# Expert weights from DRAM tile by tile, and activations kept on chip

## What was changed

A DRAM buffer holds each expert's gate, up and down weights side by side (768 floats for each of 128 partitions). During grouped attention, SyncE copies the weights into it from the inputs, DRAM to DRAM, in 96 transfers. In the sparse experts' loop SyncE reads the expert number and fetches that expert's 384 KB into one of four buffers, three steps ahead; the row tiles have four buffers where they had two. The split engines read the fetched buffer at a fixed place. The transposed activations stay on chip from the first stage to the linear stage; there only the row-major activations are reloaded, by GpSimd, which splits all four batches at the stage's start. Before the sparse experts, the semaphores of route and shared expert are cleared and freed, followed by a barrier of all engines. The core of the diff:

```diff
-        self.xT_kept = dram("xT_kept", [P, C, T], F32)
-
-        self.xs, self.ys = dram("expert_rows", [(STEPS + 2) * XT, QD], F32), dram("expert_out", [STEPS * XT, QD], F32)
+
+        self.w_rows = dram("expert_weights", [E, P, EW], F32)
+
+        self.xs, self.ys = dram("expert_rows", [(STEPS + UNROLL) * XT, QD], F32), dram("expert_out", [STEPS * XT, QD], F32)
...
+            nc.clear_and_free_semaphores(nc.allocated_since(before))
+            nc.all_engine_barrier()
...
-        xT = [sb(mem, f"lin_xT_{s}", [P, C, T], F32R) for s in ("hi", "lo")]
+        xT = self.xT
...
-                for i, (_, place, src) in enumerate(batch_parts(0)):
-                    sp.dma_start(place, src).then_inc(x_in[0][i], 16)
...
+                def load_x(b):
+                    _, place, src = rows_of(b)
+                    pool.dma_start(place, src).then_inc(x_in[b % 2], 16)
+
+                for b in range(2):
+                    load_x(b)
...
+                split_x(0)
+                load_x(2)
+                split_x(1)
+                load_x(3)
+                split_x(2)
+                split_x(3)
...
-                for i, (part, place, _) in enumerate(batch_parts(0)):
-                    act.wait_ge(x_in[0][i], 16)
-                    nc.scalar.activation(part[0], place, ACT.Copy).then_inc(x_hi, 1)
...
-                for i, (part, place, _) in enumerate(batch_parts(0)):
-                    dve.wait_ge(x_hi, SPLIT + i + 1)
-                    nc.vector.tensor_tensor(part[1], place, part[0].bitcast(F32), ALU.subtract).then_inc(x_lo, 1)
...
+                for e in range(E):
+                    for a, name in enumerate(("weg", "weu")):
+                        dst = self.w_rows[e, :, a * C * I:(a + 1) * C * I].rearrange("p (c i) -> p c i", c=C)
+                        sp.dma_start(dst, ins[name][e].rearrange("(c p) i -> p c i", p=P)).then_inc(packed, 16)
+                    sp.dma_start(self.w_rows[e, :, 2 * C * I:EW], ins["wed"][e]).then_inc(packed, 16)
                 sp.wait_ge(cleared, 16 * blank.shape[0])
+                sp.wait_ge(packed, 16 * 3 * E)
...
-                pool.dma_start(self.xT_kept, x2T[:, :, :]).then_inc(kept, 16)
...
-                part = E // 4
-                for e in range(0, E, part):
-                    for a, name in enumerate(("weg", "weu")):
-                        dst = self.wgu[:, a, e:e + part, :].rearrange("p e (c i) -> p (e c) i", c=C)
-                        sp.dma_start(dst, ins[name][e:e + part].rearrange("e (c p) i -> p (e c) i", p=P)).then_inc(self.w_in, 16)
-                    sp.dma_start(self.wd[:, e:e + part, :], ins["wed"][e:e + part].rearrange("e i n -> i e n")).then_inc(self.w_in, 16)
...
-        rows = sb(mem, "ex_rows", [P, V, XH, QD], F32)
+        rows = sb(mem, "ex_rows", [P, U, XH, QD], F32)
+
+        fetched = sb(mem, "ex_fetched", [P, U, EW], F32)
...
+                def fetch(e, u):
+                    sp.dma_start(fetched[:, u % U, :], self.w_rows[bass.ds(e, 1)].rearrange("e p n -> p (e n)")).then_inc(w_in[u % U], 16)
+
+                first = experts(mybir.EngineType.SP, 0, FETCH, 1)
+                for u in range(U):
+                    sp.dma_start(rows[:, u, :, :], by_tile[u]).then_inc(row_in[u], 16)
+                for u in range(FETCH):
+                    fetch(first[u], u)
...
+                    e = experts(mybir.EngineType.SP, it, U, FETCH + 1)
                     for u in range(U):
                         v = u % V
                         sp.wait_ge(*x_ps.now(it, u + 1))
-                        sp.dma_start(rows[:, v, :, :], by_tile[bass.ds(it * U + (V + u), 1)].rearrange("n p h d -> p (n h) d")).then_inc(row_in[v].sem, 16)
+                        sp.dma_start(rows[:, u, :, :], by_tile[bass.ds(it * U + (U + u), 1)].rearrange("n p h d -> p (n h) d")).then_inc(row_in[u], 16)
+
+                        sp.wait_ge(*(w_lo.now(it, u) if u else w_lo.before(it, U)))
+                        sp.wait_ge(*d_lo.now(it, u + 1))
+                        fetch(e[u], u + FETCH)
...
-                        nc.scalar.activation(w[0][:, v, :].rearrange("p (a n) -> p a n", a=2), gate_up(e[u + 1]), ACT.Copy).then_inc(w_hi.sem, 1)
+                        act.wait_ge(w_in[u], it * 16 + 16)
+                        nc.scalar.activation(w[0][:, v, :], gate_up(u), ACT.Copy).then_inc(w_hi.sem, 1)
```

More of the change, by code:

```diff
@@ L52 @@
 ZROWS = 4
+EW = 2 * C * I + QD
 class Stage:
@@ L119, in __init__ @@
         self.xn_rows, self.moe_rows = dram("xn_rows", [T, QD], F32), dram("moe_rows", [P + T, QD], F32)
-        self.xT_kept = dram("xT_kept", [P, C, T], F32)
-        self.xs, self.ys = dram("expert_rows", [(STEPS + 2) * XT, QD], F32), dram("expert_out", [STEPS * XT, QD], F32)
+        self.w_rows = dram("expert_weights", [E, P, EW], F32)
+        self.xs, self.ys = dram("expert_rows", [(STEPS + UNROLL) * XT, QD], F32), dram("expert_out", [STEPS * XT, QD], F32)
         with ExitStack() as ctx:
-            self.ctx = ctx
+            self.ctx = self.stage_sems = ctx
             sb = self.sb
@@ L137, in __init__ @@
             self.accT = sb(ctx, "accT", [P, C, T], F32)
+            self.xT = [sb(ctx, f"xT_{s}", [P, C, T], F32R) for s in ("hi", "lo")]
             with ExitStack() as near:
@@ L142, in __init__ @@
                 self.ln1q = sb(near, "ln1q", [P, C], F32)
-                self.xT = [sb(near, f"xT_{s}", [P, C, T], F32R) for s in ("hi", "lo")]
                 self.cs, self.cs_in = sb(near, "cos_sin", [P, 2, S], F32), self.sem("cos_sin_in")
@@ L148, in __init__ @@
                     self.grouped_attention(mem)
[L149 to L161, removed]
-                with ExitStack() as mem:
-                    self.sparse_experts(mem)
+            with ExitStack() as rows:
+                self.xr = [sb(rows, f"xr_{s}", [P, C, T], F32R) for s in ("hi", "lo")]
+                self.scattered = self.sem("scattered")
+                self.xr_rows = sb(rows, "xr_rows", [P, NT, QD], F32)
+                before = nc.snapshot_sems()
+                with ExitStack() as mem:
+                    self.route(mem)
+                with ExitStack() as mem:
+                    self.shared_expert(mem)
+            nc.clear_and_free_semaphores(nc.allocated_since(before))
+            nc.all_engine_barrier()
+            with ExitStack() as mem:
+                self.sparse_experts(mem)
             with ExitStack() as mem:
@@ L172, in sem @@
     def sem(self, name):
-        return self.ctx.enter_context(self.nc.semaphore(name))
+        return self.nc.alloc_semaphore(name=name)
     def stage(self, name, per):
@@ L322, in linear_attention @@
         x_raw = sb(mem, "lin_x_raw", [P, C * S], F32)
-        places = [q[:, i:i + 2, :].rearrange("p t n -> p (t n)") for i in (0, 2)] + [x_raw[:, :], got[:, :, :].rearrange("p s d -> p (s d)")]
+        places = [x_raw[:, :], got[:, :, :].rearrange("p s d -> p (s d)")]
         got_at = sb(mem, "moe_at", [P, SIDE], I32)
@@ L334, in linear_attention @@
         zeroed, zeroed_dve = self.sem("lin_zeroed"), self.sem("lin_zeroed_dve")
-        x_in = [[self.sem(f"lin_x_in{n}_{i}") for i in range(2)] for n in ("", "_later")]
-        x_hi, x_lo, SPLIT = self.x_hi, self.x_lo, 2 * B * C
+        x_in = [self.sem(f"lin_x_in{i}") for i in range(2)]
         xp_hi, xp_lo = (self.sem(f"lin_{n}") for n in ("xp_hi", "xp_lo"))
@@ L378, in tile, with rows_of @@
             return ps[:, ring.bank((kind, b, i)), :]
[L380 to L388, removed]
+        def rows_of(b):
+            rows = self.xn_rows.rearrange("(t p) d -> p t d", p=P)
+            return [x[:, TB * b:TB * (b + 1), :] for x in xn], places[b % 2].rearrange("p (t d) -> p t d", d=QD), rows[:, TB * b:TB * (b + 1), :]
         def finished(b):
@@ L429, in _, with split_x @@
                 pool.wait_ge(zeroed, len(zeros))
[L431 to L445, removed]
+                def split_x(b):
+                    part, place, _ = rows_of(b)
+                    pool.wait_ge(x_in[b % 2], 16 * (b // 2 + 1))
+                    nc.gpsimd.tensor_copy(part[0], place).then_inc(xp_hi, 1)
+                    pool.wait_ge(xp_hi, b + 1)
                     nc.gpsimd.tensor_tensor(part[1], place, part[0].bitcast(F32), ALU.subtract).then_inc(xp_lo, 1)
-                    pool.wait_ge(xp_lo, n + 1)
+                    pool.wait_ge(xp_lo, b + 1)
                 def scale_and_gather(g, b, t):
@@ L475, in _ @@
                         scale_and_gather(0, b, t)
[L476 to L479, removed]
                 with pool.Fori(1, NG) as g:
@@ L744, in _ @@
                             pe.wait_ge(*w_lo.now(g, 1))
-                        pe.wait_ge(*split(b, 1))
                         for t in range(TB):
@@ L762, in _ @@
                         last.then_inc(ks_ps.sem, 1)
-                        pe.wait_ge(*split(b, 2))
+                        pe.wait_ge(xp_lo, b + 1)
                         for c in range(C):
@@ L803, in grouped_attention @@
```

(53 more changed lines are left out.)

## What the kernel has to compute

```python
xn = layernorm(x)
# branch 1
q, k, v = relu(xn @ Wq), relu(xn @ Wk), xn @ Wv           # per head
lin = (q @ (k.T @ v)) / clip(q @ k.sum(tokens), 1e-6) @ Wo + bo
# branch 2
x2 = xn + causal_attention(rmsnorm(xn, ln1_w)) @ wo
xf = rmsnorm(x2, ln2_w)
probs = softmax(xf @ gate_w.T)
sel = top_k(probs + bias_e, 4);  rw = probs[sel] / sum(probs[sel])
moe = sum over the 4 chosen experts e of rw * ((silu(xf @ weg[e]) * (xf @ weu[e])) @ wed[e])
shared = (silu(xf @ wsg) * (xf @ wsu)) @ wsd
out = x + lin + x2 + moe + shared
```

## Baseline

| what | us |
|---|---|
| median of 3 runs | 1539.24 (1534.95 to 1543.66) |
| span of the profiled execution | 1540.5 |
| TensorE busy in it | 1343.5 (87%) |
| VectorE busy | 1097.1 (71%) |
| ScalarE busy | 811.0 (53%) |
| GpSimd busy | 688.3 (45%) |
| DMA traffic | 119.12 MB, mean 77 GB/s |

### Its profile

One profiled execution on the slowest core, in us unless ns is written; L12 is line 12 of the kernel. 1 busy time (PEld: TensorE's weight loads), 2 busy tenths in 40 slices (PEclk: granted clock), 3 DMA queues, 4 the chain that ended last, 5 costly groups with the idle time before them and its releaser, 6 DMA issues. The chain is left out here.

```text
span 1540.5 us, 26455 instructions
## 1 busy us (share of the span) xinstructions
PE 1343.5 (87%) x7853; PEld 1170.8 (76%) x7853; DVE 1097.1 (71%) x2321; ACT 811.0 (53%) x1883; POOL 688.3 (45%) x737
## 2 busy tenths in 40 slices
PE   3899989998999899975235999979999999999996
PEld 3788868887888688863125999968888888888885
DVE  7688777886877688736524888878667776677665
ACT  3677666766766677634003778843334334333431
POOL 2455545554555455512775555566412322232221
PEclk8999999999999899997577999979999999999998
DMA  5200000000650000009323666663010111101003
GB/s 172 70 15 1 3 22 15 1 2 23 272 221 1 2 1 2 1 17 307 106 102 118 199 202 203 201 191 89 28 48 27 51 32 50 48 27 54 27 20 120
DMA packets 85572, 119.12 MB, mean 77 GB/s; under 512 B 7744, under 2 KB 67168, under 8 KB 85344
## 3 DMA queue, kind: packets, MB, share of 16 engines
q1 hardware_dynamic: 75872, 93.66, 19.1%
q0 software_dynamic: 7152, 22.03, 4.4%
q10 hardware_dynamic: 2448, 2.23, 0.4%
HBM read 64.80 MB, written 53.08 MB: 77 GB/s over the span
## 5 line engine op out<-in xcount | busy, mean ns | idle before, releaser
L933 POOL TENSOR_TENSOR gqa_prob<-gqa_prob,gqa_rinv 128x128 f32<-128x128 f32 (+3 forms) x260 | 213.6, 851 | 201.5 <-DVE gqa_rinv L1120 201.5
L459 POOL TENSOR_TENSOR lin_qn<-lin_q,lin_rn 128x512 f32<-128x512 f32 x64 | 75.4, 1179 | 300.4 <-DVE lin_rn L609 282.8
L985 ACT ACTIVATE gqa_prob<-ps,gqa_nmax 128x128 f32<-128x128 f32 (+3 forms) x260 | 133.8, 527 | 75.5 <-DVE gqa_nmax L1091 75.4
L926 POOL TENSOR_TENSOR gqa_t<-gqa_swap,sinr 128x512 f32<-128x512 f32 x80 | 104.6, 1308 | 110.9 <-ACT gqa_swap L972 110.9
L1091 DVE CUSTOM_DVE_ANT_0 ps<-ps,mask 128x128 f32<-128x128 f32 (+3 forms) x260 | 119.3, 516 | 8.4 <-PE ps L110 6.6
L108 PE MATMUL ps<-gqa_k_hi,gqa_q_hi 128*128 128x128 f32 (+3 forms) x260 | 89.9, 346 | 31.1 <-DVE gqa_q_lo L1114 14.5
L108 PE MATMUL ps<-lin_w_hi,lin_xT_hi 128*128 128x512 f32 x256 | 107.3, 419 | 7.9 <-DVE lin_w_lo L595 7.9
L1130 DVE TENSOR_TENSOR gqa_pT_lo<-ps,gqa_pT_hi 128x512 fp32r<-128x512 f32 (+1 forms) x198 | 105.8, 586 | 0.0
L109 PE MATMUL ps<-lin_w_lo,lin_xT_hi 128*128 128x512 f32 x256 | 104.2, 407 | 0.0
L110 PE MATMUL ps<-lin_w_hi,lin_xT_lo 128*128 128x512 f32 x256 | 103.6, 405 | 0.0
L601 DVE TENSOR_TENSOR lin_qk<-lin_q,lin_ksum 128x512 f32<-128x512 f32 x64 | 73.9, 1154 | 37.0 <-ACT lin_ksum L555 36.2
(11 more groups left out here) (319 smaller groups left out, 4578.2 us busy)
## 6 DMA issues: line engine op xcount, KB each, us to landing
expert_rows<-gqa_zero SPq DMA_DIRECT2D x35, 512.0 KB, 6.4
ex_rows<-expert_rows SPq DMA_DIRECT2D x70, 256.0 KB, 2.7
expert_out<-ex_y SPq DMA_DIRECT2D x68, 256.0 KB, 2.2
wd<-in_wed SPq DMA_DIRECT2D x4, 1024.0 KB, 10.6
moe_rows<-moe_sum ACTq DMA_DIRECT2D x17, 128.0 KB, 1.7
x<-in_x SPq DMA_DIRECT2D x4, 512.0 KB, 6.6
xn_rows<-xf SPq DMA_DIRECT2D x4, 512.0 KB, 2.9
gqa_raw<-in_wq SPq DMA_DIRECT2D x4, 512.0 KB, 4.5
```

The lines of the kernel that those rows point to most:

```text
L459: nc.gpsimd.tensor_tensor(qn[:, t, :].rearrange(each, h=GH), q[:, t, :].rearrange(each, h=GH), rn[:, t, :].unsqueeze(2).to_broadcast([P, G ...
L926: nc.gpsimd.tensor_tensor(t2[:, r % 2, :], swap[:, r % 2, :], sinr[:, batch * S:(batch + 1) * S], ALU.mult).then_inc(t2_done.sem, 1)
L933: last = nc.gpsimd.tensor_tensor(at, at, rinv[:, n % 2, i:i + 1].to_broadcast([P, (i + 1) * P]), ALU.mult)
L985: nc.scalar.activation(prob[:, n % 2, off[i]:off[i + 1]], score(n, i), ACT.Exp, bias=nmax[:, n % 2, i:i + 1], scale=-1.0, accum_out=rsum[: ...
```

## A guess before measuring

The prediction took TensorE to bound the expert loop before the change and the DMA queue after it. Its terms summed as 1539 + 11 + 3 - 3 = 1550 us, with a range of 1535 to 1572 us.

## Timing with the edit

New time over old: 1.0068, so slower.

The changed kernel took 1550.84 us (median of 7 runs, 1546.46 to 1552.96), the kernel before 1540.03 us in the same comparison (7 runs, 1534.95 to 1545.87). The ratio is 1.0068 with a 95% interval of 1.0048 to 1.0087: slower by 0.7%. The profiled execution after spans 1548.2 us, that of before 1540.5 us.

A forecast was written before the change was run, and what follows sets the result against it.

The forecast's parts named there:

- 11 us of loss in the expert loop: Expert loop: added fetches cost 7 us at the cheap price, up to 32 us at the other; 11 us taken.
- the loop passes from TensorE to the DMA queue: Expert loop: 384 KB more per step lifts the DMA share from 0.66 to 1.04 to 1.18, so the queue limits.
- Deeper buffers for rows and weights smooth the traffic: Expert loop: reason for taking 11 us of loss within the 7 to 32 us priced.
- The cheap price: Expert loop: added traffic priced like the zero stores, 400 GB/s at share 1, giving share 0.38 and 7 us.
- The sum of shares: Expert loop: old DMA share 0.66 plus 0.38 to 0.52 for the added 150 GB/s, giving 1.04 to 1.18.
- The removed load during routing: Routing: the old weight load is taken away but lies off the path, as scatters were spaced evenly with or without it.
- Plus 3 us: Before the expert loop, behind the last scatter: semaphore clearing, barrier and first fetch add 3 us.
- Minus 3 us: Linear stage's start: the wait for reloaded activations, and the first projection's 2.9 us behind it, goes, saving 3 us.
- The other side: Expert loop: packet times overlap better under load, the queue keeps up, only the start is gained; time near 1536 us.

## Afterwards

### Why the prediction came out as it did

**The time and the place were right, the mechanism in the loop was not.** The forecast was 1550 us with 11 us of loss in the expert loop; 1550.84 us and 11.9 us were measured. That the numbers met is in good part luck: the 11 us were picked between 7 and 32 us for a queue that cannot keep up, and what cost 9.6 us behind the loop's first three steps was something else. The step "the loop passes from TensorE to the DMA queue" failed. It priced the added 384 KB per step at a DMA share of 0.38 to 0.52, on top of 0.66, and concluded that the queue could not keep up. It can: the share came to 0.96, and with two more output buffers alone it came to 1.00 at 345 GB/s, while the loop behind its first three steps ran as fast as in the kernel before (166.76 against 166.77 us).

**The main cause of the slowdown** is the landing time of the output stores, through two output buffers. The fetches share the queue with the stores, and a store's median landing grew from 2.2 to 4.3 us. VectorE's copy into the next output buffer then waited 26.5 us in 35 waits; the low parts that TensorE needs next stand behind that copy in VectorE's program, and TensorE lost some 0.5 us about once in four steps. Giving the output tile four buffers instead of two, with everything else kept, took 9.7 of the 11.9 us out of the loop and brought the kernel from a ratio to the kernel before of 1.0068 to 1.0023. Halving the fetched bytes brought the loop to 176.1 us, where the kernel before has 176.0 us, and the ratio to 0.9991. So it takes both: the fetches that make the stores land late, and the two buffers that cannot bridge it. The reads of the expert numbers, which open a hole in SyncE's issues, may add to it: without them the loop's trace was 4.0 us shorter, but the timed runs (1547.65 against 1550.84 us) do not show it clear of noise. The remaining 2.2 us with four buffers are the first three steps, where the first fetch is awaited.

**"Deeper buffers for rows and weights smooth the traffic"**, the reason given for choosing 11 us, was true of those two: with four output buffers ScalarE still waited 21.3 us for fetched weights, and TensorE lost 0.2 us behind VectorE. The step overlooked the third stream, the stores, whose two buffers were not deepened.

**The cheap price was the fitting one.** The prediction priced the added traffic by two stretches of the kernel before. The 4-KB zero stores (400 GB/s at share 1) came closer than the old weight load (291 GB/s). The sum of shares still came out a little high: it gave 1.04 for steps of 2.6 us, and with four output buffers, at such steps, 1.00 was measured. The changed loop moved 326 GB/s at 0.96, which is 340 GB/s at share 1, where the loop before had 199 at 0.66, which is 302 GB/s. But rows and outputs move in packets of 1 KB and the fetched weights in packets of 3 KB, so whether the fuller queue or the larger packets make the share cheaper is not separated by any run.

The Trainium skill's page "DMA: Bandwidth & Descriptors", section Specifications, gives a fabric ceiling of 435 GB/s and an HBM limit of about 358 GB/s for one core. The loop with four output buffers, at 345 GB/s, stays under both. The zero stores of the kernel before do not stay under the second: at share 0.79 they averaged 316 GB/s, and in slices of 1.5 us they moved up to 426 GB/s. So what was measured here stays under 435 GB/s, and passes 358 GB/s where the core only stores.

**The removed load during routing gave next to nothing**, as the prediction had it: from GpSimd's first scatter to its last it took 86.1 us after and 85.8 us before. The loop's first transposes came at 826.9 us, against 828.0 us, and at 827.3 to 828.3 us in the three runs of the changed kernel with one thing altered. **"Plus 3 us" for the border and the first fetch** was right: from the last scatter to the next stage's first work it took 7.62 us after (814.98 to 822.60 us) and 6.95 us before. That is some 0.7 us for the clearing of semaphores and the barrier (the three runs had 7.61 to 7.62 us), and the first fetch cost the 2.3 us in the loop's first three steps.

**"Minus 3 us" at the linear stage's start**, for the activations no longer reloaded, failed as a net gain. ScalarE's wait for reloaded activations and the first projection's 2.9 us wait did vanish, and from the stage's first transfer to its first projection it took 9.9 us instead of 11.7 us. But that transfer came 3.1 us later behind the last expert step, so that the time from the last step's transposes to the first projection grew from 18.0 to 19.3 us. The last output copy waited for a store too. SyncE's last store is followed by the linear stage's first transfer after 4.6 us (1019.62 to 1024.20 us), 2.8 us before (1007.52 to 1010.29 us). And TensorE now waited 11.4 us for buffers that GpSimd clears only after it has issued the two loads that it took over (0.83 and 0.80 us). With half of the bytes the part was 17.6 us; no run moved the two loads.

**A gain that was not forecast** lies inside the linear stage, and its cause is open: from the first projection to the end it took 514.1 us, 518.5 us before, and 514.8 to 515.4 us in the three runs with one thing altered. It is not a shorter wait. TensorE was idle for 21.9 us there after and for 20.9 us before (counted up to 1548 and 1540 us), but busy for 492.0 us instead of 497.2 us with the same matmuls, at a granted clock of 0.98 instead of 0.97. GpSimd has four splits of activations in the stage instead of six. In the first 40 us TensorE was busy for 40.00 us at clock 0.97 after, and for 38.43 us at 0.95 before. Whether the change raised the clock, by the splits or the reloads that it takes away, was not tried. Part of the gain may also be that of one execution: the traced one of the kernel before had a mean clock of 0.939, where 22 of its 25 later runs had 0.940 to 0.948. So the forecast 3 us for keeping the activations on chip are not shown as a whole; the trace shows 1.8 us of them at the stage's start.

**The other side** of the forecast, 1536 us if packets overlap better under load and the queue keeps up, had the queue right: with four output buffers it kept up. The time did not come about, because the landing time of the stores, not the throughput, had become the limit.

### What to carry to other kernels

When traffic is added to a queue that has room, ask not only whether the bytes fit, but what the longer landing does to every transfer that was there before: here the stream with two buffers gave way, since the next work of its engine stood behind the waiting copy. Before a new stream is shrunk or spread, give the old streams the buffers that the longer landing asks for; here two more output tiles bought back 6.7 us of the 10.8 us in the timed runs. The Trainium skill's page "DMA: Bandwidth & Descriptors", section "Issuing engines are not separate DMA queues", says that transfers started by different engines run on the same 16 DMA engines and interleave; no run here moved the fetches to another engine.

### What the runs showed of the hardware

The median landing of the same 256-KB store follows the DMA share of the loop, with nearly the same instructions around it:

| kernel | DMA share | GB/s | store lands after, median us |
|---|---|---|---|
| before | 0.66 | 199 | 2.2 |
| half of the bytes | 0.86 | 274 | 3.1 |
| after | 0.96 | 326 | 4.3 |
| after, no reads of expert numbers in the loop | 0.98 | 335 | 4.3 |
| four output buffers | 1.00 | 345 | 4.9 |

A share of 1.00 was no sign of a queue that holds the kernel up: in that run TensorE was busy for 171.83 of 173 us. And reading four expert numbers on SyncE took some 0.6 us, an estimate from two runs: between a store and the next row load there were 1.75 us (median) at an iteration's border with the reads, in the run with half of the bytes, and 1.15 us without them, where it was 0.65 us within an iteration.
